# A gated cross-attention block: where the transposed, normalised x comes from

## The diff under test

The input x comes a second time, laid out transposed (`xT`). For batches 1 to 15 the mean and 1/sigma of x, made from x in rows as before, are kept beside those of x1, transposed with them by one S, stored in DRAM as rows and read back broadcast over 128 partitions (`x_mr`); VectorE normalises the transposed x with them (`x_norm`), ScalarE makes the high half and VectorE the low half (`x_lo`). The transposes T remain for batch 0 only. In `FILL` both T are gone, and V 0 stands ahead of S. The rsqrt steps of x and x1 are done at once, in step 5. Core of the diff:

```diff
@@ -57,17 +57,18 @@
     FILL = [(0, "K", 0), (0, "V", 4), (1, "K", 1), (1, "O", 0), (1, "Q", 2), (2, "K", 2), (2, "O", 1), (2, "V", 5),
-            (3, "K", 3), (4, "K", 4), (4, "Q", 3), (5, "K", 5), (5, "T", 0), (5, "T", 1), (6, "K", 6), (6, "U", 0),
-            (6, "U", 1), (7, "K", 7), (7, "Q", 0), (7, "S", 0), (7, "V", 0), (8, "K", 8), (8, "V", 1), (9, "K", 9),
+            (3, "K", 3), (4, "K", 4), (4, "Q", 3), (5, "K", 5), (6, "K", 6), (6, "U", 0),
+            (6, "U", 1), (7, "K", 7), (7, "Q", 0), (7, "V", 0), (7, "S", 0), (8, "K", 8), (8, "V", 1), (9, "K", 9),
             (10, "K", 10), (10, "Q", 1), (10, "V", 2), (11, "K", 11), (11, "V", 3)]
     OWN = [("K", i) for i in range(8)] + [("V", 4), ("V", 5), ("Q", 2)]
     FILL_FIRST = [(0, "K", 8), (1, "K", 11), (2, "T", 0), (2, "T", 1), (3, "Q", 0), (4, "Q", 1), (5, "V", 0), (6, "V", 1),
                   (7, "K", 9), (8, "K", 10)]
-    FILL_0 = [f for f in FILL if f[1] in "KQTV" and f[1:] not in (("V", 4), ("V", 5))]
-    FILL_0 += [(0, "V", 6), (1, "V", 7), (2, "V", 4), (2, "V", 5)]
+    FILL_0 = [f for f in FILL if f[1] in "KQVS" and f[1:] not in (("V", 4), ("V", 5))]
+    FILL_0 += [(0, "V", 6), (1, "V", 7), (1, "S", 1), (2, "V", 4), (2, "V", 5)]
     FILL_LAST = [f for f in FILL if f[1] == "O" or f[1:] in OWN]
     FILL_LAST += [(2, "Q", 3), (4, "U", 0), (5, "U", 1), (9, "S", 0)]
     FILL_0.sort(key=lambda f: f[0])
...
@@ -234,7 +239,7 @@
         hid_hl = ctx_hl[:].rearrange("p c a t s -> p (c a t s)")[:, 0:8 * T].rearrange("p (s a k l) -> p s a k l", s=2, a=2, k=2)
         norm = xnT[:].rearrange("p a t l -> p (a t l)")[:, 0:2 * T].rearrange("p (a l) -> p a l", a=2).bitcast(F32)
         outT = probs_flat[:, 0:KT * T].rearrange("p (t l) -> p t l", t=KT)
-        resT = x_pair[:].rearrange("p a t d -> p (a t d)")[:, 0:KT * T].rearrange("p (t l) -> p t l", t=KT)
+        resT = v_flat[1][:, 0:KT * T].rearrange("p (t l) -> p t l", t=KT)
         y_ps = scores_ps
         hid_ps = [fill_ps[:, 0, :], fill_ps[:, 1, :], fill_ps[:, 2, :], heads_ps[:]]
...
@@ -329,12 +337,29 @@
                         load_ctx(b + 1, nh, npar, {1: 0, 2: 1, 7: 2}[s])
                     if s == 8 and attends(b):
-                        alone(sp, s_x1, 2 * b)
-                        load_x(x_res, b, s_xr_in)
-                    if s == 9 and prepares(b, 2):
-                        alone(sp, full["T"], nth("T", b, 1))
+                        alone(sp, full["U"], 2 * b)
+                        alone(sp, s_bn[1], 2 * b)
+                        load_x(x_res[:], b, s_xr_in)
+                    if known(b, -1) and s == 4:
+                        alone(sp, full["T"], 2)
+                        load_x(x_ln[0:LT], 1, s_x_in)
+                    if s == (1 if known(b, 0) else 0) and attends(b) and prepares(b, 2):
+                        alone(sp, s_bn[0], 2 * (b + 2))
                         load_x(x_ln[0:LT], b + 2, s_x_in)
+                    if s == 0 and attends(b) and prepares(b):
+                        alone(sp, s_x_lo, b)
+                        sp.dma_start(x_t[:], io["xT"][bass.ds(b + 1, 1)].rearrange("a p t l -> p (a t) l")
+                                     ).then_inc(s_xT_in, 16)
+                    if s == 3 and attends(b) and prepares(b):
+                        alone(sp, s_stat_st, 16 * (b + 1))
+                        alone(sp, s_x_lo, b)
+                        for m in range(2):
+                            sp.dma_start(x_mr[:, m, :], scr["stat"][m, bass.ds((b + 1) * L, L)].partition_broadcast(P)
+                                         ).then_inc(s_mr_in, 16)
                     for kind, i in fills_at(b, s):
                         if kind == "K":
                             gather_k(b, i)
...
@@ -592,8 +618,10 @@
                     last = three_terms(ps[0:ST, :], lambda kt, a: ctx_hl[:, c, a, kt, r * ST:(r + 1) * ST],
                                        lambda kt, a: w["V"][:, a, kt, :], **first)
                 elif kind == "Q":
-                    if i == 0:
-                        pe.wait_ge(done["T"], nth("T", b, 1))
+                    if i == 0 and known(b, -1):
+                        pe.wait_ge(done["T"], 2)
+                    elif i == 0:
+                        pe.wait_ge(s_x_lo, n)
                     first = {}
                     if known(b, -1) and i == 0:
...
@@ -608,8 +636,8 @@
                     last = three_terms(ps[0:LT, :], lambda kt, a: oT[:, a, kt, i * LT:(i + 1) * LT],
                                        lambda kt, a: w["O"][:, a, kt, :])
                 elif kind == "S":
-                    pe.wait_ge(s_ln[1], LN_STEPS * b)
-                    last = pe.transpose(ps[0:4, 0:LT], mv[:, 1].rearrange("p m t -> p (m t)"), ident[0:LT, 0:LT])
+                    pe.wait_ge(s_rsqrt, RSQRT_STEPS * (nth("S", b, i) + 1))
+                    last = pe.transpose(ps[0:8, 0:LT], mv[:].rearrange("p w m t -> p (w m t)"), ident[0:LT, 0:LT])
                 else:
                     pe.wait_ge(s_x1, 2 * (b - 1) + i + 1)
                     for kt in range(KT):
...
@@ -741,8 +767,8 @@
                     at(act, s_q_in[i % 2], 16 * COPIES * (2 * n + i // 2))
                     nc.scalar.copy(q_stage[:, i % 2, HI, :], ps[:, 0:L]).then_inc(hi["Q"], 1)
                 elif kind == "S":
-                    at(act, s_stat_st, 16 * (b - 1))
-                    nc.scalar.copy(st_row[:], ps[0:4, 0:LT]).then_inc(done["S"], 1)
+                    at(act, s_stat_st, 16 * (nth("S", b, i) - 1))
+                    nc.scalar.copy(st_row[:], ps[0:8, 0:LT]).then_inc(done["S"], 1)
                 elif kind == "V":
                     raise AssertionError("values leave by leave_v")
                 else:
...
@@ -785,6 +811,11 @@
                             nc.scalar.activation(gate[:], g_in[:], ACT.Tanh).then_inc(s_gate, 1)
                     elif s in CTX_SPLITS and prepares(b):
                         ctx_hi(b + 1, nh, npar, CTX_SPLITS[s])
+                    if s == 5 and attends(b) and prepares(b):
+                        act.wait_ge(s_x_norm, b + 1)
+                        act.wait_ge(full["Q"], KT * (b + 1))
+                        nc.scalar.copy(xnT[:, HI], x_t[:]).then_inc(s_x_hi, 1)
                     if known(b, B - 1):
                         if s == 3:
                             e_hi(0, 1, 0)
...
@@ -870,37 +901,67 @@
                 nc.vector.tensor_tensor(part[:, LO], w_raw_3d[n], part[:, HI].bitcast(F32),
                                         ALU.subtract).then_inc(s_w_lo, 1)
-            def layernorm(which, n, src, dst, ready, parts=(0, 1, 2)):
-                steps = [lambda t=t: nc.vector.bn_stats(stats[:, which, t, :], src[:, t, :]) for t in range(2)]
-                steps += [lambda t=t: nc.vector.bn_aggr(mv[:, which, :, t], stats[:, which, t, :]) for t in range(2)]
-                steps += list(rsqrt_steps(nc, mv[:, which, 1, :], nv[:, which, :], ntmp[:, which, :], mv[:, which, 1, :]))
-                for i, step in enumerate(steps):
-                    if (0 if i < 4 else 1) not in parts:
-                        continue
-                    if i in (2, 3):
-                        own(dve)
-                    step().then_inc(s_ln[which], 1)
-                    dve.wait_ge(s_ln[which], LN_STEPS * n + i + 1)
-                for t in range(2 if 2 in parts else 0):
-                    last = nc.vector.tensor_scalar(dst[:, t, :], src[:, t, :], mv[:, which, 0, t:t + 1],
-                                                   mv[:, which, 1, t:t + 1], ALU.subtract, ALU.mult)
-                if 2 in parts:
-                    last.then_inc(ready, 1)
-            def ln_x(n, *parts):
-                if 0 in parts:
-                    dve.wait_ge(s_x_in, 16 * (n + 1))
-                layernorm(0, n, x_ln[0:LT], x_ln[0:LT], s_xn, parts)
-            def ln_x1(b, *parts):
-                if 0 in parts:
-                    dve.wait_ge(s_x1, 2 * b)
-                    at(dve, full["S"], b - 1)
-                layernorm(1, b - 1, x1, None, None, parts)
+            def bn(which, n, src):
+                for t in range(2):
+                    nc.vector.bn_stats(stats[:, which, t, :], src[:, t, :]).then_inc(s_bn[which], 1)
+            def aggr(which, n):
+                dve.wait_ge(s_bn[which], 2 * (n + 1))
+                for t in range(2):
+                    own(dve)
+                    nc.vector.bn_aggr(mv[:, which, :, t], stats[:, which, t, :]).then_inc(s_aggr[which], 1)
+            def rsqrt(k, *aggregated):
+                for which, n in aggregated:
+                    dve.wait_ge(s_aggr[which], 2 * (n + 1))
+                var = mv[:, :, 1, :]
+                for i, step in enumerate(rsqrt_steps(nc, var, nv[:], ntmp[:], var)):
+                    step().then_inc(s_rsqrt, 1)
+                    dve.wait_ge(s_rsqrt, RSQRT_STEPS * k + i + 1)
+            def ln_first():
+                dve.wait_ge(s_x_in, 16)
+                bn(0, 0, x_ln[0:LT])
```

(99 more changed lines are left out.)

## The computation

```python
def _layernorm(x, axis=-1, eps=1e-05):
    m = jnp.mean(x, axis=axis, keepdims=True)
    v = jnp.var(x, axis=axis, keepdims=True)
    return (x - m) / jnp.sqrt(v + eps)

# x (16, 224, 512), ctx (16, 750, 512), 16 heads of 32, all float32
q = (_layernorm(x) @ Wq.T).reshape(B, L, H, D) * scale
k = (ctx @ Wk.T).reshape(B, -1, H, D)
v = (ctx @ Wv.T).reshape(B, -1, H, D)
scores = jax.nn.sigmoid(jnp.einsum('blhd,bshd->bhls', q, k))
o = jnp.einsum('bhls,bshd->blhd', scores, v).reshape(B, L, E)
x = x + jnp.tanh(g_xattn[0]) * (o @ Wo.T)
# 8 experts, each for two batches; w1 (8, 512, 2048), w2 (8, 2048, 512)
tokens = _layernorm(x).reshape(8, 448, 512)
h = jax.nn.gelu(jnp.einsum('etd,edf->etf', tokens, w1) + b1[:, None, :])
x = x + jnp.tanh(g_ffn[0]) * (jnp.einsum('etf,efd->etd', h, w2) + b2[:, None, :])
```

## Baseline

| | before |
|---|---|
| median of 3 executions (lowest, highest) | 1739.19 us (1735.68, 1746.36) |
| the profiled execution: its time, its span | 1737.11 us, 1735.4 us |
| mean granted clock of TensorE | 0.997 |
| stage of attention, about | the first 1100 us |
| one product or difference of 128x896 on VectorE, in the expert stage (L1013, L1016) | 1084 ns |
| one layernorm pass over 112x512 on VectorE (L888) | 546 ns |

### Its profile

How to read it: one execution, slowest core, us unless ns; L and a number is a source line. 1 busy time by engine, 2 the same in 40 slices (tenths; PEclk the granted TensorE clock), 3 DMA queues, 4 the chain that set the end, 5 groups by cost and what they waited for, 6 DMA issues and landing times.

```text
span 1735.4 us, 34539 instructions
## 1 busy us (share of the span) xinstructions
PE 1708.7 (98%) x12560; PEld 1511.3 (87%) x12560; DVE 707.8 (41%) x1328; ACT 777.0 (45%) x1020; POOL 209.1 (12%) x301
## 2 busy tenths in 40 slices
PE   7999999999999999999999999899999999999999
PEld 6888888888888888888888888799999999999998
DVE  5333323323333333233233332455555564655553
ACT  5545545445445455454454454533333333333332
POOL 1112112212112112122121111000000000000000
PEclk9999999999999999999999999999999999999999
DMA  7757667567566577676676676555262535435251
GB/s 246 202 168 212 197 185 205 175 191 211 168 199 200 167 208 199 179 208 175 187 207 172 200 204 199 160 163 174 95 219 96 197 118 174 142 126 174 97 185 58
DMA packets 193132, 305.41 MB, mean 176 GB/s; under 512 B 24624, under 2 KB 148048, under 8 KB 192976
## 3 DMA queue, kind: packets, MB, share of 16 engines
q1 hardware_dynamic: 169696, 225.73, 45.4%
q0 software_dynamic: 23280, 77.64, 12.9%
HBM read 224.74 MB, written 78.54 MB: 175 GB/s over the span
## 4 chain that ended last, share of the span: by engine, by line
PE 93%; ACT 2%; issue 2%; DVE 1%; DMA 1%; SPq 0%; ACTq 0%; POOLq 0%; DVEq 0%
PE fill_ps L513 39%; PE scores_ps L676 18%; PE fill_ps L657 13%; PE heads_ps L559 9%; PE scores_ps L545 9%; PE heads_ps L657 4%; ACT probs L714 1%; PE fill_ps L573 1%; ACT k_stage L739 1%; DVE k_stage L921 0%; DMA k_scr<-k_stage 0%; PE scores_ps L513 0%; ACT x1T L751 0%; DMA probs<-WKT_in 0%; ACT ctx_hl L700 0%
## 5 line engine op out<-in xcount | busy, mean ns | idle before, releaser
L714 ACT ACTIVATE probs<-scores_ps 125x1792 f32<-125x1792 f32 x192 | 320.4, 1669 | 115.5 <-PE heads_ps L559 71.9
L513 PE MATMUL fill_ps<-ctx_hl,wK 128*128 128x250 f32 x2304 | 310.9, 285 | 9.0 <-DVE wK L870 8.3
L676 PE MATMUL scores_ps<-ctx_hl,wK 128*128 128x448 f32 x1536 | 316.7, 362 | 0.4 <-ACT st_row L745 0.4
L513 PEld LDWEIGHTS fill_ps<-ctx_hl,wK 128*128 128x128 f32 x2304 | 284.9, 191 | 31.7 <-issue 26.2
L676 PEld LDWEIGHTS scores_ps<-ctx_hl,wK 128*128 128x128 f32 x1536 | 288.0, 188 | 20.5 <-issue 0.7
L513 PE MATMUL fill_ps<-wV,ctx_hl 128*125 128x512 f32 x1152 | 287.5, 399 | 3.9 <-DVE k_stage L921 3.8
L513 PEld LDWEIGHTS fill_ps<-wV,ctx_hl 128*125 128x125 f32 x1152 | 208.6, 186 | 56.9 <-issue 6.6
L657 PE MATMUL fill_ps<-wQ,wV 128*128 128x448 f32 x1152 | 243.0, 365 | 0.0
L473 POOL DMA_DIRECT2D k_scr<-k_stage x192 | 139.7, 727 | 812.2 <-DVE k_stage L921 790.4
L657 PEld LDWEIGHTS fill_ps<-wQ,wV 128*128 128x128 f32 x1152 | 216.0, 188 | 16.8
L545 PE MATMUL scores_ps<-q_st,k_st 96*125 96x224 f32 x1536 | 201.5, 274 | 6.3 <-ACT probs L714 2.2
(11 more groups left out here) (77 smaller groups left out, 1370.6 us busy)
## 6 DMA issues: line engine op xcount, KB each, us to landing
k_st<-k_scr SPq DMA_DIRECT2D x576, 125.0 KB, 3.1
v_sb<-w_in SPq DMA_DIRECT2D x96, 512.0 KB, 4.4
k_scr<-k_stage POOLq DMA_DIRECT2D x192, 250.0 KB, 4.0
ctx_raw<-ctxT_in SPq DMA_DIRECT2D x48, 500.0 KB, 5.4
q_st<-q_scr SPq DMA_DIRECT2D x192, 112.0 KB, 3.3
k_stage<-w_in SPq DMA_DIRECT2D x32, 512.0 KB, 3.6
q_scr<-q_stage POOLq DMA_DIRECT2D x64, 224.0 KB, 3.8
x_ln<-x_in SPq DMA_DIRECT2D x16, 448.0 KB, 4.8
```

The source lines that it names most:

```text
L513: last = pe.matmul(out_, lhsT(kt, a), rhs(kt, c), start=(kt == 0 and t == 0), stop=(kt == KT - 1 and t == 2))
L676: last = pe.matmul(y_ps[:, dt, 0:T], w2[:, slot, a, k, dt * P:(dt + 1) * P], hid_hl[:, slot, d, k, :], start=(c == 0 and k == 0 and t == 0 ...
L714: nc.scalar.activation(probs[0:ST, s % 3], scores_ps[0:ST, :, 0:2 * L], ACT.Sigmoid, scale=SCALE).then_inc(s_probs, 1)
```

## Timing with the edit

New time over old: 0.9959, so close to no change.

| | before | after |
|---|---|---|
| median of 20 executions (lowest, highest) | 1738.41 us (1734.89, 1746.36) | 1731.16 us (1726.18, 1737.78) |
| ratio after/before, 95% interval | | 0.9959 [0.9948, 0.9970] |
| the profiled execution: its span | 1735.4 us | 1729.0 us |
| mean granted clock of TensorE | 0.997 | 0.998 |

The account below looks back on a forecast made before the run. The prediction took TensorE to bound the attention stage. It summed -10.2 us (transposes of x), -4 us (waits for k_stage) and +1 us (statistics transpose, first batch) to about -13 us: 1726 us, range 1716 to 1738.

Parts of the forecast that it names:

- two terms of the sum: Attention stage: -10.2 us for removing the transposes of x, -4 us for the waits for k_stage.
- the likeliest case: Whole kernel: a change within 1%, chance 0.71, against 0.23 for faster and 0.06 for slower by over 1%.
- That is 0.68 us a batch, 10.2 us in all: K group to heads on TensorE: 3.15 us with the eight transposes of x, 2.47 us without, in 15 batches.
- an instruction taken off a busy TensorE counts in full: Attention stage: TensorE bounds it; work moved to other engines is free unless TensorE begins to wait for it.
- I count 4 us: Step 7: with values and statistics exchanged, the 14 waits for k_stage, 4.5 us, should go; 4 us counted as gain.
- two fills fewer move V 0 to another bank: Step 7: with two fills fewer V 0 takes the bank U 1 left, no longer that of K 7.
- its likeliest loss: After step 5's burst on VectorE, K 6 leaves only a few tenths before K 7 needs its bank: a short wait.
- the way to end slower: VectorE, held in step 5, leaves K 6 some 2 us late in 15 batches: 30 us lost, about 1756 us.
- The rows through DRAM: Statistics stored in DRAM and read back: they have over half a batch to arrive.
- booked at +1 us: One more transpose of statistics and a longer first batch cost about 1 us by estimate.

## Review

### Why the range held and two terms of the sum did not

**The forecast and the outcome.** Forecast were about 13 us less (0.8%), a range of 1716 to 1738 us, and as the likeliest case a change within 1%. Measured was 7.25 us less (0.41%): inside the range, but little more than half of the sum.

**What made the kernel faster.** The main cause of the 7.25 us is the order of two fills in step 7, not the transposes that left TensorE. With V 0 (values) put ahead of S (statistics) and nothing else changed, the kernel before ran at 0.9952 of its time; with everything changed but this order it ran at 1.0007. The values V 0 used to take the PSUM bank of K 7, three fills before them, while VectorE was still emptying it: in each of the batches 1 to 14 they began 0.05 to 0.13 us after VectorE had finished. One place earlier they take the bank of U 1, which in the batch shown had been empty for 2.8 us.

**The step that failed: "That is 0.68 us a batch, 10.2 us in all".** The prediction took the start-to-start time of the eight transposes of x as gained, since TensorE was busy all but a few tenths of each batch. Measured was 0.10 us a batch, 1.4 us in the 14 typical ones. The transposes stood in step 5, where one K group of 1.4 us is all that lies between two sets of scores, and these have to be 2.88 us apart: 1.07 us until the sigmoid starts, 1.67 us of sigmoid, 0.14 us of hand-over. Before, they were 2.98 us apart. With the transposes gone TensorE waited 0.44 us for the sigmoid instead; such waits rose from 2.2 us (3 times) to 9.3 us (20 times). Eight idle transposes put back into that slot cost nothing that can be measured (1731.33 us, 0.9958 of the kernel before, against 0.9959 without them), the same eight one step later made it 1744.88 us (1.0020), and moving the transposes of x1 into the slot brought 1725.86 us (0.9911), where the prediction had 0.992 for the change itself. The Trainium skill, "ScalarE: Activation LUTs", section "What ACT_TABLE_LOAD costs", puts an activation with an immediate scale and bias at 186 ns and 0.833 ns for each element of a partition, which makes 1.68 us by estimate for this sigmoid of 1792; the trace agrees with 1.67 us. Whether a sigmoid in smaller pieces would bring the scores closer together, no run here shows.

**The premise behind it was wrong**, that an instruction taken off a busy TensorE counts in full. It was read from the waits that the profile listed; but a wait that other work just fills is listed nowhere. The trace of before showed it all the same: the sigmoid ended at 538.81 us, the scores started at 539.05 us. The Trainium skill, "Perfetto Trace Analysis", section "Optimization Strategies", says: "When the matmul engine is idle waiting for other engines to finish their work, optimize those engines that are blocking the critical path to keep the matmul engine going." In step 5 of the kernel before TensorE was not idle, yet ScalarE was within 0.10 us of being the engine that it waits for; in the changed kernel TensorE was idle there for 0.44 us.

**Mis-sized the other way: "I count 4 us" for the new order.** The prediction took the listed waits for k_stage, 4.5 us in 14, as what the order costs. The mechanism was right, the waits fell to 0.9 us (twice); 13 of the 14, 3.8 us, had been those of V 0. But steps 7 and 8 together gave 7.2 us. From the start of Q 0 to the start of V 0 it took 548.98 - 547.09 = 1.89 us before and 679.64 - 678.31 = 1.33 us after, so the bank had held V 0 up by 0.56 us. Only 0.29 us of this is listed, because S ran in the other 0.27 us: the same error as above, a wait that other work fills. The reason given beside it, that two fills fewer move V 0 to another bank, plays no part: with both transposes kept and only the order changed V 0 is off K 7's bank too, and the waits fell to 0.7 us (once). With 1.4 us for the transposes and 7.2 us for the order the sum would have been 7.6 us, close to the measured 7.25 us. The two errors partly cancelled, so that the total of 13 us missed by 6 us; with the transposes alone set right it would have come to 4.4 us, with the order alone to 16.4 us, 9 us too much. That they cancelled was luck.

**Right:** the prediction named as its likeliest loss that VectorE, busy with the new passes over x in step 5, would empty K 6 too late for K 7, and a delay of 2 us there as the way to end slower. Neither came: VectorE had emptied K 6 at 676.27 us, 0.62 us before K 7 began at 676.89 us. The rows through DRAM were in time, and 10.3 MB more of transfers (305.41 to 315.75 MB) cost nothing that shows in a typical batch. One more transpose of statistics and a longer first batch had been booked at +1 us; in the profiled executions the first batch came out at -0.2 us and the time ahead of it at -0.8 us.

**Left open.** In the one profiled execution the last batch and what follows took 1.6 us longer, with a wait for q_st of 2.9 us against 2.0 us. The kernel before with the new order alone has the same 2.9 us, so the transposed x is not needed for it; more was not isolated. The rare longer step 9 goes with ScalarE's waits for the context: 4.3 us before, 13.0 us after, 24.5 us with the transposes of x1 moved. It doesn't come from the added transfers alone, as these waits are 9.6 us in the kernel before with the new order, which has none of them, and 5.0 us in the changed kernel with the old order, which has them all. Last, in two of the seven profiled executions (idle transposes in step 6, transposes of x1 in step 5) the expert stage took 634.5 and 634.4 us where the others took 629 us, with no wait and a granted clock of 1.00 in its full stretches. Why is open, and so is whether it belongs to these kernels or to these executions.

### What to carry to other kernels

On an engine that is busy 98% of the span an instruction is still worth only what the next fixed pair of events allows. Before removing work, find the events around its slot that another engine holds apart (here scores, sigmoid, scores), subtract that engine's chain from the present distance, and count no more than the difference; beyond that, the removed work is worth its time only if other work moves into the hole. Take a listed wait as a lower bound too: what runs during it hides the rest, and the delay is read from when the instruction could have begun. And when a change brings a small re-ordering with it, time that re-ordering alone.

### What the runs showed of the hardware

The cost of a small TensorE instruction depends on its neighbours. One transpose of 112x112 between a 512-wide group and the scores took 0.03 us from start to start, although it is listed with 0.26 us. Ahead of a 512-wide group it stood 0.23 to 0.59 us before the group's start, but each time that start came 0.05 to 0.13 us after VectorE had emptied the bank, so no run shows its own cost there. Eight transposes in a row cost 0.68 to 0.71 us a set, although each is listed with 259 ns.

The distance of two sets of scores that wait only for the sigmoid between was constant at 2.88 to 2.89 us in all of the batches 1 to 14 of three kernels (after, with idle transposes in step 6, and with the old order), so here such a floor could be read to a hundredth of a microsecond from one occurrence. And the next limit shows itself early. As TensorE's typical batch shrank from 67.84 us (before) over 67.30 (the new order alone) and 67.21 (after) to 66.50 us (transposes of x1 moved), the waits of ScalarE for context tiles grew from 3 over 9 and 11 to 15, while the median transfer time of these tiles stayed at 5.3 to 5.4 us.
